# Value sums of softmax attention taken for two row blocks at once, with projections read from the normalised input itself

### What is the reference?

```
h = (x - mean) / sqrt(var + 1e-5)          # layernorm, no weights
q, k, v = h @ w_q, h @ w_k, h @ w_v        # 16 heads of 64
dot = (q/8) @ (k/8).T, causal mask         # scale 1/sqrt(64) on both
att = softmax(dot)
x = x + concat_heads(att @ v) @ w_u + b_u
```

### What does the change do?

The value sums of row blocks pi-1 and pi (pi odd) are taken together, in odd steps only: for each key block k both row blocks are streamed as 256 columns, and the last key block, which only row block pi needs, as 128. PT gets a layout that puts the two row blocks of one key block side by side. The q, k and v projections read XT; the copy `xb` of the batch, its DMA loads and the first copies by ScalarE and GpSimd are gone. The four loops over pairs are written out in full (`for j in range`) instead of hardware loops, and the first q and k weights of a pair come in one load.

```diff
-def transpose_x(nc, X, XT, xb, rstd, shift, ident, ident_loaded, banks):
+def transpose_x(nc, X, XT, rstd, shift, ident, ident_loaded, banks):
...
-                if g < N // GC:
-                    act.wait_ge(copied, g + 1)
-                    nc.scalar.activation(xb[:, 0, g * GC:(g + 1) * GC], XT[:, g * GC:(g + 1) * GC], ACT.Copy)\
-                        .then_inc(doubled, 1)
-
-        @block.gpsimd
-        def _(pool):
-            pool.wait_ge(copied, N // GC)
-            pool.nop(nofuse=True)
-            nc.gpsimd.tensor_copy(xb[:, 1, :], XT[:, 0:N])
...
-        PT = sb("PT", [P, 2, 2, N])
+        PT = sb("PT", [P, 2, 2, BT, 2, P])
...
+        def groups_free(pair, i):
+            return ONE + max(0, (BT * pair + i - 1) // 2)
+
+        def groups_done(pair, i):
+            return ONE + GT * pair + (i + 1) // 2
...
-            with sp.Fori(0, NP // 2) as j:
+            for j in range(NP // 2):
...
-                    sp.dma_start(xb[:, u, :], XT[:, ds(batch * N, N)]).then_inc(pair_loaded[u], 16)
...
-                last = nc.tensor.matmul(G[:, :], wqk[:, par, "qk".index(kind), :], xb[:, par, cols],
+                last = nc.tensor.matmul(G[:, :], wqk[:, par, "qk".index(kind), :],
+                                        XT[:, batch * N + half * GC:batch * N + (half + 1) * GC],
                                         start=True, stop=True)
...
-                if pi % GT == 0:
+                if pi % GT == 1:
                     pe.wait_ge(o_copied, 2 * (2 * j + u) + 1 + pi // GT)
                 for k in range(pi + 1):
+                    lo = 0 if k < pi else 1
                     for h in range(2):
-                        last = nc.tensor.matmul(O[OWN[h], (pi % GT) * P:(pi % GT + 1) * P],
-                                                V[:, pu, k, h * HD:(h + 1) * HD], PT[:, h, pi % 2, k * P:(k + 1) * P],
+                        last = nc.tensor.matmul(O[OWN[h], (pi % GT - 1 + lo) * P:(pi % GT + 1) * P],
+                                                V[:, pu, k, h * HD:(h + 1) * HD],
+                                                PT[:, h, pi // 2 % 2, k, lo:, :].rearrange("p t q -> p (t q)"),
                                                 start=(k == 0), stop=(k == pi))
                 last.then_inc(summed, 1)
...
-            with pe.Fori(0, NP // 2) as j:
+            for j in range(NP // 2):
...
-                        sum_values(j, u, i)
+                        if i % 2:
+                            sum_values(j, u, i)
                         turn(j, u, i, 1)
...
-                        act.wait_ge(summed, ONE + 2 * BT * j + BT * u + i)
-                    nc.scalar.activation(PT[:, 1, pi % 2, a * P:b * P], TP[(m + r) % 2][:, 0:(b - a) * P],
+                        act.wait_ge(summed, groups_free(2 * j + u, i))
+                    nc.scalar.activation(PT[:, 1, pi // 2 % 2, a:b, pi % 2, :],
+                                         TP[(m + r) % 2][:, 0:(b - a) * P].rearrange("p (k q) -> p k q", q=P),
                                          ACT.Copy).then_inc(pt_act, 1)
```

More of the change, by code:

```diff
@@ L169, in transpose_x @@
         copied = ctx.enter_context(nc.semaphore("copied_a"))
-        doubled = ctx.enter_context(nc.semaphore("doubled_a"))
         block = ctx.enter_context(nc.Block())
@@ L232, in attention_a @@
         wqk = sb("wqk", [P, 2, 2, P])
-        xb = sb("xb", [P, 2, N])
         QT = sb("QT", [P, N])
@@ L341, in _ @@
                 for u in range(2):
-                    for q in range(2):
-                        sp.dma_start(wqk[:, u, q, :], wqk_in[u][:, q, :]).then_inc(pair_loaded[u], 16)
+                    sp.dma_start(wqk[:, u, :, :], wqk_in[u]).then_inc(pair_loaded[u], 16)
             @block.gpsimd
@@ L349, in _ @@
                 nc.gpsimd.memset(OT[:, :], 0.0)
-                nc.gpsimd.memset(PT[:, :, 0, :], 0.0)
+                nc.gpsimd.memset(PT[:, :, 1, :, :, :], 0.0)
                 nc.gpsimd.memset(rowsum[:, 1, :, :], 1.0)
@@ L356, in attention_a @@
         layernorm(nc, X, mean_var, rstd, shift, "a", await_x, load_all)
-        transpose_x(nc, X, XT, xb, rstd, shift, ident, ident_loaded,
+        transpose_x(nc, X, XT, rstd, shift, ident, ident_loaded,
                     [S[h][:, k * GC:(k + 1) * GC] for h in range(2) for k in range(2)])
@@ L362, in _ @@
         def _(sp):
-            with sp.Fori(0, NP // 2) as j:
+            for j in range(NP // 2):
                 for u in range(2):
                     nxt = 2 * ((j + 1) % 4) + u
-                    batch = ((j + 1) // 4) % 4
                     sp.wait_ge(proj_ready, len(FIRST) + (2 * j + u) * BT)
@@ L376, in _, with pair_fill @@
             sp.wait_ge(cst_loaded, 32)
-            sp.wait_ge(pair_loaded[0], 32 * (NP // 2 + 1))
-            sp.wait_ge(pair_loaded[1], 32 * (NP // 2 + 1))
+            sp.wait_ge(pair_loaded[0], 16 * (NP // 2 + 1))
+            sp.wait_ge(pair_loaded[1], 16 * (NP // 2 + 1))
             sp.wait_ge(wu_loaded[0], 16 * (NP // 2))
             sp.wait_ge(wu_loaded[1], 16 * (NP // 2 + 1))
-        def pair_fill(kind, half, par, n):
+        def pair_fill(kind, half, par, n, batch):
             cols = slice(half * GC, (half + 1) * GC)
             if kind in "qk":
-                last = nc.tensor.matmul(G[:, :], wqk[:, par, "qk".index(kind), :], xb[:, par, cols],
+                last = nc.tensor.matmul(G[:, :], wqk[:, par, "qk".index(kind), :],
+                                        XT[:, batch * N + half * GC:batch * N + (half + 1) * GC],
                                         start=True, stop=True)
@@ L392, in pair_fill @@
                 for k in range(GT):
-                    t = half * GT + k
-                    last = nc.tensor.matmul(G[:, k * P:(k + 1) * P], xb[:, par, t * P:(t + 1) * P], wv[:, n, :],
+                    t = batch * BT + half * GT + k
+                    last = nc.tensor.matmul(G[:, k * P:(k + 1) * P], XT[:, t * P:(t + 1) * P], wv[:, n, :],
                                             start=True, stop=True)
@@ L401, in _ @@
             pe.sem_inc(summed, ONE)
-            pe.wait_ge(pair_loaded[0], 32)
+            pe.wait_ge(pair_loaded[0], 16)
             pe.wait_ge(cst_loaded, 32)
@@ L406, in _ @@
                 pe.wait_ge(g_dve, g_before(FIRST, n, "dve"))
-                pair_fill(kind, half, 0, 0)
+                pair_fill(kind, half, 0, 0, 0)
             pe.wait_ge(cst_cast, 2)
@@ L474, in _ @@
                         if i == 0:
-                            pe.wait_ge(pair_loaded[1 - u], 32 * (j + 1) if u == 0 else 32 * (j + 2))
+                            pe.wait_ge(pair_loaded[1 - u], 16 * (j + 1) if u == 0 else 16 * (j + 2))
                         pe.wait_ge(g_act, A_FIRST + (2 * j + u) * A_PAIR + g_before(FILLS, i, "act"))
@@ L481, in _ @@
                         n = (2 * (j % 4) + 1 if u == 0 else 2 * ((j + 1) % 4)) if kind == "v" else 0
-                        pair_fill(kind, half, 1 - u, n)
+                        pair_fill(kind, half, 1 - u, n, (2 * j + u + 1) // PAIRS % B)
                         if i == 2:
@@ L494, in _ @@
                 turn(J, 0, 0, h)
-            for i in (0, 1):
-                sum_values(J, 0, i)
+            sum_values(J, 0, 1)
             for half in range(2):
@@ L503, in _ @@
                 pe.wait_ge(g_dve, D_FIRST + NP * D_PAIR + half)
-                pair_fill("y", half, 1, PAIRS - 1)
+                pair_fill("y", half, 1, PAIRS - 1, 0)
             for g in range(NG):
@@ L560, in copy_output @@
                 pi = (i - 2) % BT
-                act.wait_ge(summed, ONE + 2 * BT * j + BT * u + i + 1)
+                act.wait_ge(summed, groups_done(2 * j + u, i))
                 if i == 5:
@@ L565, in copy_output @@
                     .then_inc(o_copied, 1)
-            with act.Fori(0, NP // 2) as j:
+            for j in range(NP // 2):
                 for u in range(2):
@@ L641, in copy_runs @@
                     if r == 0:
-                        dve.wait_ge(summed, ONE + 2 * BT * j + BT * u + i)
-                    nc.vector.tensor_copy(PT[:, 0, pi % 2, a * P:b * P], TP[r % 2][:, 0:(b - a) * P])\
+                        dve.wait_ge(summed, groups_free(2 * j + u, i))
+                    nc.vector.tensor_copy(PT[:, 0, pi // 2 % 2, a:b, pi % 2, :],
+                                          TP[r % 2][:, 0:(b - a) * P].rearrange("p (k q) -> p k q", q=P))\
                         .then_inc(pt_dve, 1)
@@ L655, in invert_sums @@
                 nc.vector.reciprocal(rinv[:, :, :], rowsum[:, par, :, :]).then_inc(rinv_ready, 1)
-            with dve.Fori(0, NP // 2) as j:
+            for j in range(NP // 2):
                 for u in range(2):
@@ L729, in _ @@
             split(0, 0)
-            with pool.Fori(0, NP // 2) as j:
+            for j in range(NP // 2):
                 for u in range(2):
```

### What does the profiler show before the change?

The page is one execution under the profiler, slowest core; times in us unless marked ns, Lnnn a source line. Parts: engine busy times, 40 slices in busy tenths (PEclk is TensorE's granted clock), DMA queues, the critical chain, the costliest instruction groups (busy, mean ns, idle before and its releaser), DMA issues. The chain is left out here.

```text
span 1790.7 us, 38264 instructions
## 1 busy us (share of the span) xinstructions
PE 1623.1 (91%) x12578; PEld 1259.4 (70%) x12578; DVE 1178.3 (66%) x2306; ACT 896.0 (50%) x1939; POOL 657.2 (37%) x389
## 2 busy tenths in 40 slices
PE   3999999999999999999999999998587996658799
PEld 1677777777777777777777777776455784546577
DVE  5566766667665776667666676666684695568567
ACT  3566666666666666666666666664131102223110
POOL 2533454344533444334443345333427001042700
PEclk9899999999999999999999999999587998958899
DMA  3000000000000000000000000000352000030201
GB/s 85 15 20 16 16 16 32 16 16 16 16 32 16 16 16 21 27 16 16 16 32 16 16 16 16 32 16 1 78 141 51 3 1 9 1 91 11 53 1 48
DMA packets 54314, 48.20 MB, mean 27 GB/s; under 512 B 12160, under 2 KB 49024, under 8 KB 53888
## 3 DMA queue, kind: packets, MB, share of 16 engines
q1 hardware_dynamic: 51968, 42.94, 8.2%
q0 software_dynamic: 2304, 4.72, 1.1%
HBM read 22.48 MB, written 8.39 MB: 17 GB/s over the span
## 5 line engine op out<-in xcount | busy, mean ns | idle before, releaser
L666 DVE TENSOR_REDUCE negmax<-S 128x1 f32<-128x640 f32 (+7 forms) x512 | 386.2, 754 | 260.0 <-PE S L425 255.0
L579 ACT ACTIVATE probs<-S,negmax 128x640 f32<-128x640 f32 (+7 forms) x512 | 379.4, 741 | 347.7 <-DVE negmax L666 332.3
L442 PEld LDWEIGHTS TP<-ident,probs 128*128 128x128 f32 x2320 | 257.3, 141 | 157.8 <-issue 143.5
L442 PE MATMUL TP<-ident,probs 128*128 128x128 f32 x2320 | 356.1, 281 | 8.3 <-ACT PT L555 7.8
L718 POOL TENSOR_TENSOR KL<-KT,KH 64x1024 fp32r<-64x1024 f32 x132 | 324.0, 2455 | 107.8 <-ACT KH L538 92.6
L455 PE MATMUL O<-PT,V 128*64 128x128 f32 x4668 | 313.1, 279 | 0.0
L422 PE MATMUL S<-KH,Q 128*128 128x512 f32 (+3 forms) x768 | 302.2, 393 | 11.5 <-POOL KL L718 11.5
L643 DVE COPY PT<-TP 128x512 f32<-128x512 f32 (+3 forms) x386 | 203.4, 555 | 151.9 <-PE TP L442 148.3
L711 POOL TENSOR_TENSOR Q<-QT,Q 64x1024 fp32r<-64x1024 f32 x66 | 156.2, 2367 | 355.5 <-ACT Q L538 333.4
L455 PEld LDWEIGHTS O<-PT,V 128*64 128x64 f32 x4668 | 250.9, 137 | 20.5 <-issue 5.5
L422 PE MATMUL S<-KL,Q 128*128 128x512 f32 (+3 forms) x768 | 256.4, 346 | 0.0
(11 more groups left out here) (174 smaller groups left out, 2110.1 us busy)
## 6 DMA issues: line engine op xcount, KB each, us to landing
xb<-XT SPq DMA_DIRECT2D x32, 512.0 KB, 3.2
wqk<-wqk_in SPq DMA_DIRECT2D x32, 128.0 KB, 2.0
table<-xn_f SPq DMA_DIRECT2D x8, 512.0 KB, 3.7
w<-w_in SPq DMA_DIRECT2D x8, 512.0 KB, 7.9
wu<-wu_in SPq DMA_DIRECT2D x33, 64.0 KB, 2.7
X<-x_in SPq DMA_DIRECT2D x4, 512.0 KB, 5.8
keyrow_f<-keyrow_in SPq DMA_DIRECT2D x4, 512.0 KB, 6.2
table<-weights_f SPq DMA_DIRECT2D x8, 256.0 KB, 2.6
```

Source lines behind the costliest of these rows:

```text
L442: last = nc.tensor.transpose(TP[n % 2][:, (k - a) * P:(k - a + 1) * P], probs[:, h, pi % 2, k * P:(k + 1) * P], ident[:, :])
L579: nc.scalar.activation(probs[:, h, i % 2, 0:w], S[h][:, 0:w], ACT.Exp, bias=negmax[:, i % 2, h:h + 1], accum_out=rowsum[:, u, i, h:h + 1]) ...
L666: nc.vector.tensor_reduce(out=negmax[:, i % 2, h:h + 1], in_=S[h][:, 0:(i + 1) * P], op=ALU.max, axis=AX.X, negate=True).then_inc(max_read ...
```

### How fast was the old version?

| | before |
|---|---|
| median of 3 runs | 1797.07 us (1796.39 to 1797.45) |
| the profiled execution | 1792.46 us, span 1790.7 us |
| granted TensorE clock, mean | 0.948 of full |
| TensorE matmul busy | 1623.1 us, 91% |
| VectorE busy | 1178.3 us, 66% |
| ScalarE busy | 896.0 us, 50% |
| GpSimd busy | 657.2 us, 37% |
| value sums (line 455), TensorE | 313.1 us, 4668 records |
| transposes of probabilities (line 442), TensorE | 356.1 us, 2320 records |

### What did the forecast say?

TensorE was taken to set the attention stage's time, close to the softmax chain, with VectorE pacing the stretch to step 5. Lost balance gave +0.85 us a pair, x 32 = +27 us, less 2 us at the start: 1822 us, range 1776 to 1842.

### Faster or slower?

The kernel now needs 1.4% more time.

The changed kernel takes 1820.71 us (median of 5 runs, 1816.0 to 1821.36), the kernel before 1796.57 us (5 runs, 1794.67 to 1797.45): a ratio of 1.0137, with a 95% interval of 1.0111 to 1.0162. It is slower by 24 us.

A forecast was written before the change was run, and what follows sets the result against it.

The forecast's parts named there:

- The column work stays, and a merged group saves a fixed cost: TensorE value sums: same columns streamed; four of eight groups per pair go, 0.15 us each, at most about 19 us.
- The stretch to step 5 is fixed by VectorE: VectorE works gapless from 618.53 to 627.9, so removing the sums of blocks 0 and 2 there shortens nothing.
- the slow cast: 1.90 us cast on VectorE; only the faster alternative had it shorten or slide once the engines shift.
- Step 7 would gain a new wait of 0.55 us: Step 6 loses its 20-record sum, 1.35 us with gap, against 0.8 us of slack before the transposes: 0.55 us new waiting.
- +0.65 and -1.35 and +0.55: Block 2's 12 records return after VectorE's stretch, +0.65 us; step 6's sum goes, 1.35 us; new waiting, 0.55 us.
- The streaming comes back later: The 1.09 us of streaming from step 6's removed sum comes back in step 7, making +0.3 us with the new wait.
- The rest of the change gains 2 us at the start: Removed input copies and loads were not waited for, perhaps 2 us at the start; unrolling removes nothing TensorE waits for.
- steps 0 and 1, where I had 0.1 us gained: Start of each pair: steps 0 and 1 together were to gain about 0.1 us.
- the way to the other side: VectorE's cast shortens or slides, waits do not appear, fixed group costs are saved: about 1777 us; chance of faster 0.24.

### Why was the prediction right?

The prediction said that the changed kernel would be slower, at 1822 us; it measured 1820.71 us, 24 us above the kernel before. The stage takes 32 pairs of heads in turn, each in eight steps, 0 to 7, and now only the odd steps hold value sums. The main cause is that the value sums moved out of the even steps: there TensorE has too little work left to cover the chain from its transposes through VectorE's copy and maximum and ScalarE's exponential and copy to its next transposes, and it stands still at fixed points of every pair, 2.68 us in all where it had been 0.68 us (table below). That was shown three ways. With the merge alone the kernel took 1827.91 us, and without it 1788.14 us. With the two row blocks summed at the changed places but in matmuls of 128 columns it took 1824.09 us, so that place and not width costs. With 0.86 us of useless transposes a pair put where a sum had been, it took 1818.92 us, not 27 us more.

- **The column work stays, and a merged group saves a fixed cost: right, but mis-sized.** I took 0.15 us a group, 0.6 us a pair. Measured: the sums of blocks 2 and 3 took 0.81 and 1.03 us from start to next start, the merged one 1.66 us (0.18 us less); the gap of 0.09 us ahead of a group and 0.05 us in the transposes behind it fall away too. That is 0.32 us a group, or 1.3 us a pair. A balance of one pair gives the same: stalls grew by about 2.0 us against the kernel before (table below), the pair by 0.82 us, so about 1.2 us a pair, 38 us in all, was saved.
- **The stretch to step 5 is fixed by VectorE, and the sums taken out of it shorten nothing: the size right, the reason half right.** From the transposes of step 2 to those of step 5 it took 11.44 us before and 11.34 us after. But I said that VectorE's queue since step 2 paces it, the slow cast above all. With that cast cut to an eighth of its columns the kernel still took 1814.53 us, only 6 us less. The cast itself went from 2.04 to 1.57 us and no further, for it ended just behind a GpSimd subtraction; and 0.47 us behind that queue ran a second chain, within step 4, of 4.34 us (transposes, VectorE's copy, its add, the maximum of head 1, exponential, ScalarE's copy) against some 3.3 us of TensorE work. With the add put behind the maximum the kernel took 1804.56 us, 0.50 us a pair back. A gapless queue names one chain, not the only one.
- **Step 7 would gain a new wait of 0.55 us, the sum of step 6 (1.35 us) less 0.8 us of slack: nearly right.** It is 0.72 us by starts: TensorE's work beside the chain fell by 1.44 us, and 0.67 us of slack was there, as the transposes start 0.14 us after the copy they wait for. From the transposes of step 5 to those of step 7 it took 10.64 us before and 10.39 us after (-0.25 us; I had +0.65 and -1.35 and +0.55, -0.15 us).
- **The streaming comes back later: right.** From there to the transposes of step 2 of the next pair, 14.87 us became 16.02 us (+1.15 us; I had +1.0 us). The three stretches sum to +0.80 us a pair, where I had +0.85 us.
- **The rest of the change gains 2 us at the start: mis-sized.** Written-out loops and projections from XT together gained 9 us (1788.14 us without the merge), and I had said that writing the loops out removes nothing that TensorE waits for. Against the kernel without the merge, the three stretches grew by 0, -0.14 and +1.16 us, 1.02 us a pair where I had 0.85: the miss is in steps 0 and 1, where I had 0.1 us gained and 0.06 us was lost, with 0.32 us of new stalls in step 0. So the merge costs 31 us (put alone into the kernel before) to 33 us (taken out of the changed one) and not 27, the rest gains 7 to 9 us and not 2, and that the two errors cancelled in the total was luck.

The stalls of one pair, each the distance of two starts less the same distance where nothing is awaited, in us:

| where | before | without the merge | after |
|---|---|---|---|
| transposes of step 0, both heads | 0.14 | 0.14 | 0.46 |
| transposes of step 3 | 0 | 0 | 0.27 |
| scores of step 5 | 0 | 0 | 0.38 |
| transposes of step 5 | 0.38 | 0.28 | 0.85 |
| transposes of step 6 | 0.16 | 0.08 | 0 |
| transposes of step 7 | 0 | 0 | 0.72 |
| sum | 0.68 | 0.50 | 2.68 |

Every new stall is in an even step or, in the odd step behind it, ahead of the value sum. This also answers the way to the other side, that the waits would not appear and the kernel take 1777 us: they appeared with the cast at 2.04 us, longer than before (1.90 us) and not shorter. The cast's length went with its start: in the kernel before, in the changed one and in that without the merge it took 1.90, 2.04 and 1.80 us, and ended each time 0.55 or 0.56 us after the GpSimd subtraction beside it.

A value sum writes its two heads to two halves of the output partitions. That such a group costs something at its edges agrees with the Trainium skill, "TensorEngine Tiling (Array Packing)", section Key Properties: changing the tiling mode drains TensorE. In this kernel a value sum starts 0.16 us after the causal matmul ahead of it, and a full-width matmul that waits for nothing 0.06 to 0.07 us after it, in merged and unmerged sums alike. No view here names the mode and no run separates it from other causes of this gap.

### What carries over to other kernels?

A bottleneck engine that is busy in 1093.7 of 1100 us of its stage, with hardly a wait, can still be one wait away from its neighbours. Before work on it is bundled, write down, step by step, the chain from its output back to its next input and the work that covers it, since moving cover from one step to the next costs what the chain then lacks, even when the total work falls. To judge such a change, time the stretches between two fixed instructions of a period, not groups of instructions. To see whether a step has slack, put useless work into it, which costs nothing where it has. When a chain is suspected, look for the next one behind it before pricing its removal.

### What did the runs show of the hardware?

- A cast on VectorE had a length that its size set only in small part: 64x1024 elements took 2.04 us in the changed kernel and 64x128 took 1.57 us, each begun 0.9 us after the start of a GpSimd subtraction of 2.38 us; a cast of the same 64x1024 form with no GpSimd work beside it took 0.69 us. The short one ended 0.09 us after GpSimd, the long one 0.55 us. The Trainium skill, "SBUF — State Buffer", section SBUF: two separate sides, has the two engines take a shared pair of ports in turn, the second waiting for the whole instruction of the first, where VectorE's instruction is in a mode with two ports or has two inputs in SBUF. These numbers agree with it, if the cast ran in such a mode, which no view here shows.
- Streaming two halves of the output partitions in turn cost the same in 28 records as in 16 for the same columns: 1.84 and 1.82 us from the instruction ahead of the group to the one behind it.
- TensorE's clock at the start differed between profiled executions before the first value sum. In the view of stretches (start:end, length, busy and records of each engine, granted clock, DMA), the first line is the kernel before, the second, in its own fence, the changed one:

```profile
26.00:60.00 34.00, 18.64 (x85) 11.82 (x86) 7.75 (x13) 10.37 (x18) 15.07 (x7) 0.75 0.06 22
```

```profile
26.00:60.00 34.00, 19.10 (x51) 10.63 (x51) 7.31 (x11) 9.46 (x16) 14.85 (x7) 0.59 0.02 6
```

In the kernel before the granted clock was 1.00 (2.4 GHz) up to 40 us and 0.56 in the mean from 40 to 48 us, a stretch in which TensorE ran no matmul, waiting 10.84 us for GpSimd; then 0.50 (1.2 GHz) to 56 us. In the changed kernel it was 0.59 from 28 to 30 us and 0.50 on to 40 us, after transposes with waits of 0.37 us, a wait of 1.50 us and a first projection of 1.10 us; the same groups in the kernel before, with the same waits, kept 1.00. The last four of the six groups of projections at the start took 2.04 to 2.08 us there and 1.10 to 1.16 us in the kernel before, and the first scores start at 52.77 and not 48.34 us. That is where the 4.2 us before the first pair's mark went. The fall came before 30 us in all six profiled executions with the changed place of the sums and between 40 and 48 us in the two others, one execution of each, though TensorE's matmuls up to there are the same; whether the change has a part in it stays open. The pace of a pair does not contain it: from 100 to 1200 us the granted clock was 1.00 in both.
